# Moving the key and value weights ahead of the first token tiles in the order of the first loads

## The edit

`Wkv` is issued directly behind `Wq`, ahead of the two loads of the first 12 sequences instead of behind them. `Wout` stays behind these, and the loop over the two parts is written out; the loads, their sizes and their semaphores are the same.

```diff
             sp.dma_start(Wq[:, :], wq).then_inc(s_wq, 16)
-            for i, r in enumerate((slice(0, FIRST), slice(FIRST, NB))):
-                sp.dma_start(XC[0:SEQ, r, :], ctx_t[r].rearrange("b s d -> s b d")).then_inc(s_in[i], 16)
-                sp.dma_start(XC[SEQ:P, r, :], x[r].rearrange("b s d -> s b d")).then_inc(s_in[i], 16)
-                if i == 0:
-                    sp.dma_start(Wkv[:, :], wkv).then_inc(s_wk, 16)
-                    sp.dma_start(Wout[:, :, :], wout.rearrange("(c p) o -> p c o", p=P)).then_inc(s_wo_, 16)
+            sp.dma_start(Wkv[:, :], wkv).then_inc(s_wk, 16)
+            sp.dma_start(XC[0:SEQ, 0:FIRST, :], ctx_t[0:FIRST].rearrange("b s d -> s b d")).then_inc(s_in[0], 16)
+            sp.dma_start(XC[SEQ:P, 0:FIRST, :], x[0:FIRST].rearrange("b s d -> s b d")).then_inc(s_in[0], 16)
+            sp.dma_start(Wout[:, :, :], wout.rearrange("(c p) o -> p c o", p=P)).then_inc(s_wo_, 16)
+            sp.dma_start(XC[0:SEQ, FIRST:NB, :], ctx_t[FIRST:NB].rearrange("b s d -> s b d")).then_inc(s_in[1], 16)
+            sp.dma_start(XC[SEQ:P, FIRST:NB, :], x[FIRST:NB].rearrange("b s d -> s b d")).then_inc(s_in[1], 16)
             sp.dma_start(X1[:, :, :], x.rearrange("(t b) s d -> (b s) t d", b=2)).then_inc(s_xp, 16)
```

## The program it belongs to

```python
def _L0_xattn_ref(x, latents, mask, Wq, Wkv, Wout, bout, ...):   # x: context, latents: tokens
    xn = layer_norm(x, g_media, b_media)
    ln = layer_norm(latents, g_latent, b_latent)
    q = (ln @ Wq).reshape(B, Q, NUM_HEADS, DIM_HEAD).transpose(0, 2, 1, 3) * scale
    kv = jnp.concatenate([xn, ln], axis=1) @ Wkv                 # 16 heads of 64
    ...
    alphas = jax.nn.softmax(sim, axis=-1)
    out = jnp.einsum('bhqf,bhfv->bhqv', alphas, v)
    return out.transpose(0, 2, 1, 3).reshape(B, Q, HIDDEN) @ Wout + bout

x = x + jnp.tanh(g_xattn[0]) * _L0_xattn_ref(ctx_1024, _layernorm(x, axis=-1), mask_BxS2_bk0, ...)
x = x + jnp.tanh(g_ffn[0]) * _L0_ffn_ref(_layernorm(x, axis=-1), ...)   # 2 layers, 8 heads, window 64
return x
```

## Baseline

| | |
|---|---|
| time, median of 3 runs | 1293.83 us (1287.85 to 1294.41) |
| the profiled execution's own time | 1291.21 us |
| its span | 1288.3 us |
| PE busy | 1159.8 us (90%) |
| DVE busy | 1025.8 us (80%) |
| ACT busy | 670.6 us (52%) |
| POOL busy | 729.3 us (57%) |
| mean granted TensorE clock | 0.981 of full speed |

### Its profile

One profiled execution on the slowest core, in us unless ns is written; L12 is line 12 of the kernel. 1 busy time (PEld: TensorE's weight loads), 2 busy tenths in 40 slices (PEclk: granted clock), 3 DMA queues, 4 the chain that ended last, 5 costly groups with the idle time before them and its releaser, 6 DMA issues.

```text
span 1288.3 us, 32966 instructions
## 1 busy us (share of the span) xinstructions
PE 1159.8 (90%) x11224; PEld 1001.0 (78%) x11224; DVE 1025.8 (80%) x2256; ACT 670.6 (52%) x1315; POOL 729.3 (57%) x919
## 2 busy tenths in 40 slices
PE   4999999999999999996888888869968888888697
PEld 3889999999999999985777777757747777777486
DVE  3789899999999999875788878847758888788586
ACT  1455555555555555553666666633336666666332
POOL 3454445455554455445777777731257777777224
PEclk9899999999999999998999999979989999999999
DMA  9300000000001000001111111110011111111001
GB/s 190 87 2 0 0 0 0 0 0 0 0 0 39 0 0 1 1 1 29 27 24 25 26 26 25 22 30 19 1 37 26 25 24 24 24 24 21 9 17 49
DMA packets 75026, 27.66 MB, mean 21 GB/s; under 512 B 56883, under 2 KB 72925, under 8 KB 74846
## 3 DMA queue, kind: packets, MB, share of 16 engines
q1 hardware_dynamic: 73244, 26.53, 9.1%
q10 hardware_dynamic: 1730, 0.43, 0.3%
HBM read 12.30 MB, written 2.10 MB: 11 GB/s over the span
## 4 chain that ended last, share of the span: by engine, by line
PE 51%; POOL 24%; issue 13%; DVE 7%; ACT 3%; DMA 1%; POOLq 1%; SPq 0%; ACTq 0%; DVEq 0%
PE bank L491 10%; PE bank L448 9%; PE bank L466 8%; PE bank L482 7%; PE bank L645 5%; POOL XC L1294 5%; POOL qr L1294 5%; PE bank L456 4%; POOL Pf L1286 4%; POOL XC L1308 4%; PE bank L471 2%; DVE ssc L1068 2%; PE bank L660 1%; POOL qr L1308 1%; DMA QP<-in_L_xattn_Wkv 1%
## 5 line engine op out<-in xcount | busy, mean ns | idle before, releaser
L1266 POOL TENSOR_TENSOR Pr<-Pr,rc 128x512 f32<-128x512 f32 x128 | 133.4, 1042 | 244.5 <-DVE rc L941 243.1
L737 ACT ACTIVATE PTh<-bank 128x512 fp32r<-128x512 f32 x128 | 76.4, 597 | 235.1 <-PE bank L456 235.1
L491 PE MATMUL bank<-Bm,YT 128*128 128x128 f32 x1024 | 147.1, 287 | 2.2 <-ACT YT L753 2.2
L466 PEld LDWEIGHTS bank<-KT,QP 128*128 128x128 f32 x1024 | 134.3, 192 | 10.9
L491 PEld LDWEIGHTS bank<-Bm,YT 128*128 128x128 f32 x1024 | 123.9, 191 | 17.8 <-ACT YT L753 3.3
L448 PE MATMUL bank<-KT,Am 128*128 128x128 f32 x1024 | 136.8, 278 | 0.5 <-ACT KT L726 0.5
L466 PE MATMUL bank<-KT,QP 128*128 128x128 f32 x1024 | 135.6, 276 | 0.0
L809 ACT ACTIVATE YT<-bank 128x1024 f32<-128x1024 f32 x64 | 65.8, 1028 | 132.9 <-PE bank L559 132.9
L448 PEld LDWEIGHTS bank<-KT,Am 128*128 128x128 f32 x1024 | 125.7, 194 | 1.3 <-ACT KT L726 0.9
L931 DVE TENSOR_REDUCE mx<-bank 128x4 f32<-128x512 f32 x128 | 88.0, 688 | 36.0 <-PE bank L471 32.4
L1068 DVE TENSOR_REDUCE ssc<-XC 128x16 f32<-128x1024 f32 x64 | 78.1, 1220 | 45.9 <-ACT XC L813 45.9
(11 more groups left out here) (173 smaller groups left out, 3177.7 us busy)
## 6 DMA issues: line engine op xcount, KB each, us to landing
VX<-V SPq DMA_DIRECT2D x128, 64.0 KB, 2.2
yc<-XC SPq DMA_DIRECT2D x64, 32.0 KB
yc<-XC SPq DMA_DIRECT2D x128, 15.8 KB
XC<-in_ctx SPq DMA_DIRECT2D x1, 1664.0 KB, 24.7
XC<-in_x SPq DMA_DIRECT2D x1, 1664.0 KB, 31.4
out<-XC SPq DMA_DIRECT2D x3, 512.0 KB, 3.2
QP<-in_L_xattn_Wkv SPq DMA_DIRECT2D x1, 1024.0 KB, 17.0
XC<-in_L_ffn_wqkv SPq DMA_DIRECT2D x2, 512.0 KB, 3.6
```

The costliest lines, as they stand in the source:

```text
L466: nc.tensor.matmul(bank[S_BANK[uu % 2]][:, i * P:(i + 1) * P], QP[:, par, b, h:h + 2, :], KT[:, par, b, :], start=(i == 0), stop=False, sk ...
L491: last = nc.tensor.matmul(bank[OUT_BANK][:, 0:DIM], YT[:, par, h, :, :], Bm[:, h, :], start=(h == 0), stop=(h == XH - 1))
L1266: pool.tensor_tensor(Pr[:, uu, :, :], Pr[:, uu, :, :], rc[:, uu, :, None].to_broadcast([P, 4, KEYS]), ALU.mult).then_inc(s_pn, 1)
```

## Forecast, written ahead of the run

It took TensorE's wait for Wkv to bound the first 24 us, then TensorE's order of work. The gain 5.2 - d summed to between 1 us gained and 1 us lost; forecast 1293.0 us, range 1287.5 to 1297.5 us.

## Timing with the edit

New time over old: 1.0037, so close to no change.

The change makes the kernel slower. Its median over 22 runs is 1292.89 us (1290.48 to 1294.89), against 1287.07 us (1281.34 to 1295.99) for 22 runs of the kernel before. The ratio is 1.0037 with a 95% interval of 1.0022 to 1.0053: 4.8 us (0.37% of 1287.07 us), within 3 to 7 us. The two medians lie 5.8 us apart, inside that interval. The median of 3 runs that the prediction started from, 1293.83 us, lay in the upper part of the old kernel's scatter. The profiled execution of the changed kernel took 1291.51 us, with a span of 1289.6 us; that of the kernel before took 1291.21 us, also above its median.

The account below looks back on a forecast made before the run.

Parts of the forecast that it names:

- likeliest gain of 0.5 us: Whole kernel: likeliest case within a sum running from a gain of 1 us to a loss of 1 us.
- 5.2 - d: Start of TensorE's weight products: gain from beginning at 18.6 + d instead of 23.79 us, d being the tokens' delay.
- the 5.2: Start of the weight products: gain in us before subtracting the tokens' delay, from 18.6 against 23.79 us.
- The d of 4 to 6 us: Loads at the start: first tokens land this much later with Wkv ahead of them, at least 4, at most about 6.
- 18.6 + d: Predicted start of the products in us: tokens at 14.10 + d, then 3.13 to VectorE's first copy and 1.4 for two copies.
- The lower bound of 4: Tokens' delay: at least 4 us by the rate of Wq, 512 KB in 3.8 us, perhaps more.
- the upper bound of 6: Tokens' delay: at most about 6 us, since the same bytes pass the queue and both loads are there at 20.18 now.
- about one for one: After the products begin, TensorE's order of work sets the pace, carrying their gain or loss to the end.
- The rival of the prediction: First tokens held back until Wout lands at about 24.8 us: d 10.7, loss 5.5 us, 1301 us with dropped clock; slower's chance 0.05.

## Looking back

### Why the forecast of no change was wrong

**The outcome.** The forecast was 1293.0 us, unchanged within the scatter, with a likeliest gain of 0.5 us. The changed kernel took 1292.89 us, but the kernel before takes 1287.07 us, and the ratio is 1.0037 (1.0022 to 1.0053), a loss of 4.8 us. The direction was wrong. That the time was met was luck: too slow a starting point (1293.83 us) and a missed loss of about 5 us cancelled.

**The main cause, shown.** Putting the 1024 KB of `Wkv` ahead of the first tokens lands the tokens about 5 us later: at 16.34 us against 11.41 us in a second trace of the unchanged kernel. VectorE takes its copies of the transposed weights in program order, behind the statistics of these tokens. Its first copy comes 3.1 us behind the tokens in either order, and TensorE's 64 weight products wait for the second. They begin at 20.89 instead of 17.66 us, and the difference of 3.2 us is still there at the last output product of the cross-attention (589.2 against 586.1 us). With TensorE's clock held at full by filler transposes in both orders, the old order took 1279.82 us and the new one 1286.65 us, with the tokens 5.55 us apart and the query products 5.5 us apart. That VectorE's program order makes the tokens bind is read from the traces; no run put its copies ahead of the statistics.

**The step that failed: what the old order waits for.** The prediction priced the gain as 5.2 - d: 5.2 us from a wait for `Wkv` until 20.18 us, less d, the delay of the tokens, taken as 4 to 6 us. The term that failed is the 5.2. It was read from one trace in which `Wkv` took 17.0 us. In the second trace of the same kernel it took 10.8 us, and in two kernels with the same order of loads, which differ only in filler on TensorE, 11.0 and 10.1 us. In the second trace the products begin 3.7 us behind the landing of `Wkv`, at 17.66 us, while the tokens alone would have let them begin at 11.41 + 3.13 + 1.4 = 15.9 us. By it the 5.2 is therefore 17.66 - 15.9 = 1.7, and 1.7 - 4.9 is the measured loss of 3.2 us. The early arrival of `Wkv`, at 9.1 us, buys little: it was one of two conditions, and the other became worse.

The d of 4 to 6 us agrees with 4.9 us against the second trace and 5.55 us in the pair with filler, but not with the trace that the prediction used: from its 14.10 us the tokens were only 2.2 us later, and the products began at 20.89 us instead of 18.6 + d = 22.6 to 24.6 us. The lower bound of 4 does not follow from the rate of `Wq` either: 512 KB in 3.8 us makes 7.6 us for 1024 KB, more than the upper bound of 6. The size of d was in part luck.

**What the prediction left out: the clock of the products.** It carried the start of the products to the end "about one for one" and took their duration as fixed. Measured were 6.94 us in the first trace of the kernel before, 11.90 us in its second trace and 11.95 us in the changed kernel, for the same 64 products: TensorE mostly at 2.4 GHz in the first, at 1.2 GHz in the others. The Trainium skill, in "TensorE: Matmul & The Clock Gate", section "What's actually happening", says that the low clock is the resting state and that activity releases it. The traces agree for long runs of transposes: in the four kernels with filler the clock rose at 10.0, 10.8, 12.3 and 14.1 us. They don't for the products: 11.9 us of them back to back passed without a rise in three executions (the kernel before, the changed kernel, and the changed kernel with its transposes held back).

**What that explains and what it doesn't.** It was supposed, as a second theory, that TensorE's 8 us of idleness between transposes and products was what cost the clock. Holding the transposes back until the tokens had landed shortened the gap to 0.86 us, and the time stayed at 1292.38 us, with products of 11.94 us. So the gap alone is not the cause. What remains is that the old order sometimes gets the full clock for the products and sometimes not (it did in one of its two traces), while its times spread from 1281 to 1296 us and those of the changed kernel only from 1290 to 1295 us. In the new order an early rise did not last: with 48 filler transposes the clock was up at 12.3 us, TensorE then waited 3.1 us for the copies, and the clock fell 1.6 us into the products. That the changed kernel, with its 8 us of waiting, loses this chance, and with it the rest of the 4.8 us beyond the 3.2 us, fits, but it is not shown: it rests on two traces of the old kernel, both of slow executions (1291.21 and 1291.75 us), and one of the new. Holding the clock up in the new order did not settle it: 1286.65 us, with a ratio to the kernel before of 1.0025 (1.0000 to 1.0051), overlaps the 1.0037 of the changed kernel. In the old order it did pay: 1279.82 us against 1284.50 us (0.9939 to 0.9992).

**The rival of the prediction** (tokens held back until `Wout` lands, 1301 us) did not come: `Wout` was issued at 4.01 us and took 15.6 us, so it landed at 19.6 us, and the tokens were there at 16.34 us.

**The base.** The forecast named the scatter of 6.6 us between the three runs, but then took their median, 1293.83 us, as the level of the kernel. It was 6.8 us above the median of 22 runs, more than the whole effect.

### What to carry to other kernels

When two loads must both be there before the work starts, ask which engine consumes each, in its program order: here VectorE's token statistics stand ahead of its weight copies, so the tokens were the load to send first. (Moving the copies ahead of the statistics would be the other way, and no run tried it.) A landing time at the start of a kernel, where many transfers share the queues, is one draw; a second trace of the unchanged kernel is worth having before a wait of it is priced. And a product's duration is no constant at the start either: check by the duration of its instructions at which of its two levels TensorE's clock is.

### What the runs showed of the hardware

- The granted clock column reads 1.00 until the first recorded change, also where TensorE runs at 1.2 GHz: in the changed kernel 64 products took 11.95 us at a printed 1.00, and with the clock really up they took 6.34 us.
- The clock did not rise in 11.9 us of unbroken products of 64 rows, in three executions, and in a fourth it stayed at a recorded 0.50 through 8.9 us of them. Once it was up it stayed up: 64 of them ran in 6.38 us (twice) and 6.34 us behind transposes of 128 rows, and where it fell, it fell only afterwards, at 24.5 and 31.2 us. In the first trace of the kernel before it rose 1.2 us into the products, right behind transposes. In the changed kernel it rose at 39.0 us, in the query products of 128 rows. Whether the number of rows is the reason is not shown.
- The same 16 transposes of `Wkv` from about 9.1 us brought a rise at 12.3 us in one execution with the new order, and none in the changed kernel, whose code is the same up to there. So whether a short burst gets the full clock differs from execution to execution.
- The load of 1024 KB (`Wkv`) took 7.4 to 7.7 us in all four traces with the new order, right behind `Wq`, but 10.1, 10.8, 11.0 and 17.0 us in the four traces with the old one, behind two loads of 384 KB in rows of 512 bytes.
